# A post-norm decoder layer on eight cores: unsplit first units, and the last sums of two layers multiplied by column halves

## The chip, the cores and the metric

The kernel runs on one Trainium2 chip, on 8 of its cores, each with its own sequence; the cores exchange nothing. The metric is the device time in microseconds (us) of the slowest core; times of a kernel are medians over runs.

## The reference

One decoder layer on a batch of 8 sequences of 128 tokens with 512 features, in float32. Cut to what matters:

```python
def attn(x):                                   # 32 heads of 128
    q, k, v = split(silu(x @ qkv_w.T))         # 4096 features each
    y = (q @ k.T * decay[head, i, j]) @ v      # decay is zero above the diagonal; in blocks in the original
    y = y * rsqrt(mean(y * y, all heads) + 1e-5) * norm_w
    return (sigmoid(x @ gate_w.T) * y) @ out_w.T

def cross(x, ctx):                             # 32 query heads, 8 key and value heads
    q, k, v = rope(x @ Wq), rope(ctx @ Wk), ctx @ Wv
    s = where(mask == 0, -1e9, q @ k.T / sqrt(128))
    return softmax(s) @ v @ Wo

def ffn(x):                                    # integer weights, hidden width 1376
    return (silu(x @ Wg.T * sg) * (x @ Wu.T * su)) @ Wd.T * sd

x = layernorm(x + attn(x))
x = layernorm(x + cross(x, ctx))
x = layernorm(x + ffn(x))                      # (x - mean) / sqrt(var + 1e-5), no weights
```

## The kernel before

**Units and the ring.** All weights are cut into units of 512 input rows by 512 columns (1,024 KB; the last parts of the FFN are narrower). `UNITS` is their order: in group g of the attention (four heads) q, k, v, gate and, from group 1 on, the output weights of group g - 1; then the first cross keys, the last attention output, both cross values, the cross queries qx with the cross outputs outx four places behind them, and at the end gate and up of the FFN in three parts and three down units. SyncE issues their loads in this order into a ring of eight slots; the load of unit n waits until unit n - 8 has been multiplied. The first two units are loaded in four pieces, the next two in two. Between units SyncE issues the small loads: the constants (identity for the turns) after unit 1, `norm_w` after unit 3, positions and rotary table in `ANGLES_GROUP`, mask and FFN scales in `MASK_GROUP`, the context in `CONTEXT_GROUP`.

**Split and whole units.** TensorE multiplies float32 in two slow passes. So most units are split: ScalarE copies half a unit (128 partitions by 1,024) to a rounded high part `w_hi` (L415), VectorE subtracts it to give the low part `w_lo` (L661, in the place of the raw weights), and TensorE forms x_hi·w_hi, x_hi·w_lo and x_lo·w_hi: twelve products of 512 columns to a unit (L999). Units in `WHOLE` skip the split; their raw floats are multiplied, which shows as eight passes of 512 columns. ScalarE and VectorE split ahead of TensorE: `ahead(name)` in their programs makes all halves up to `hi_until` or `lo_until` of that unit, at that place in the engine's order. The order on each engine is written out by hand, with semaphore waits.

**A group of the attention.** TensorE: q(g), the turn (transpose through the identity, L1052) of z(g - 1), k(g), turn of q, v(g), turn of k, gate(g), the scores (L1074), out(g - 1) into the bank `acc`, then `times_v`, probs times v into the bank `y_ps` (L1086). ScalarE: squares of y_ps (L441, for the norm over all heads), silu of q, k, v, a tanh for the gate, y_hi, and halves of weights between them: after the tanh `ahead(("out", g - 1))`, then the squares of that group. VectorE: z = (gate + 1)·y_ps (L685) as soon as the squares are done, y = turned z times `nw`, y_lo, the copy k_t of the turned keys (L785), probs = scores·decay (L794), and halves of weights. The angles for the rotation are picked from the table at `ANGLES_GROUP`. The attention ends in x_res = acc·rms_inv + x_res (L848) and a layer norm.

**The cross layer's end.** After the last queries TensorE turns the softmaxed probs, multiplies them with the values into y_ps (L1172; ScalarE copies the turned probs to `p_t` first, L436), and ScalarE copies y_ps to `yx_full` for whole outputs. The outputs 4 to 7 run behind each other into `acc`. ScalarE makes halves of the first FFN units between these copies. After output 7 come two products on zeros (`keep_clock`), VectorE's x_res = acc + x_res (L917), statistics, aggregate, centring (`centre`), the turn of x (`turn_x(2)`, which waits for `centred`), one more product on zeros, and the first product of the FFN.

**The FFN's end.** The three down units go into `acc` (`down(n)`, the last one with 352 rows: nine products); VectorE then does x_res = acc·scale + x_res (L960), statistics, centring, and the final scaling, and SyncE stores x_res in one transfer.

Of the kernel before, what the change touches and what calls it, by code (L numbers as in the profile page):

```python
# [53 lines left out]
ANGLES_GROUP, MASK_GROUP, CONTEXT_GROUP = 3, 4, 5  # L54
# [24 lines left out]
def _turns():  # L79
# [7 lines left out]
    for i in range(1, GROUPS + 2):  # L87
# [4 lines left out]
        if i == 4:  # L92
# [18 lines left out]
WHOLE = {UNIT[name] for name in (("q", 0), ("k", 0), ("out", GROUPS - 1), ("outx", 0), ("outx", 1), ("outx", 6),  # L111
# [6 lines left out]
          2: [slice(0, 2), slice(2, 4)], 3: [slice(0, 2), slice(2, 4)]}  # L118

# [51 lines left out]
def build(nc, x_t, x_rows, ctx_t, pos, mask, weights, ffn_weights, ffn_scales, norm_w, decay, rope_table, consts, out):  # L171
# [62 lines left out]
    stats = sb("stats", [P, 6])  # L234
# [28 lines left out]
    y_ps = nc.alloc_psum_tensor("y_ps", [P, DIM], FP32)  # L263

# [41 lines left out]
    normed = sem("normed")  # L306
    angles_scaled = sem("angles_scaled")
# [48 lines left out]
    with nc.Block() as block:  # L356

        @block.sync
        def _(sp):
# [17 lines left out]
            load_unit(2)  # L377
            load_unit(3)
            sp.dma_start(nw[:, :], norm_w).then_inc(norm_w_in, 16)
            for n in range(4, len(UNITS)):  # L380
                load_unit(n)
                kind, g = UNITS[n]
                if (kind, g) == ("q", ANGLES_GROUP):
                    sp.dma_start(pos_i[:, :], pos.partition_broadcast(P)).then_inc(pos_in, 16)
                    sp.dma_start(table[:, :, :], rope_table).then_inc(table_in, 16)
# [9 lines left out]
            sp.wait_ge(normed, 3)  # L395
            sp.dma_start(out, x_res[:, :]).then_inc(stored, 16)
            sp.wait_ge(stored, 16)
# [7 lines left out]
        def _(act):  # L405
# [80 lines left out]
            for g in range(GROUPS):  # L486
# [19 lines left out]
                ahead(("gate", g))  # L506
# [7 lines left out]
                if g >= 1:  # L514
                    ahead(("out", g - 1))
# [128 lines left out]
        def _(dve):  # L644
# [73 lines left out]

            def centre(n):

                link(nc.vector.bn_stats(stats[:, :], x_res[:, :]))  # L721
                nc.vector.bn_aggr(mean_var[:, :], stats[:, :]).then_inc(var_done, 1)
                dve.wait_ge(var_done, n + 1)
                nc.vector.tensor_scalar(x_res[:, :], x_res[:, :], mean_var[:, 0:1], None, ALU.subtract)\
                    .then_inc(centred, 1)
# [3 lines left out]
                dve.wait_ge(centred, n)  # L729
# [38 lines left out]
            for g in range(GROUPS):  # L768
                if g >= 1:
                    gate_y(g - 1)  # L770
                ahead(("q", g))
                if g >= 1:
# [4 lines left out]
                else:  # L777
                    dve.wait_ge(norm_w_in, 16)
                    link(nc.vector.tensor_scalar(nw[:, :], nw[:, :], 0.5, None, ALU.mult))
# [6 lines left out]
                ahead(("gate", g))  # L786
# [9 lines left out]
                if g >= 1:  # L796
                    ahead(("out", g - 1))
# [545 lines left out]
```

## Time and profile before

| what | us |
|---|---|
| median of 3 runs (279.28, 277.76, 279.48) | 279.28 |
| the profiled execution | 279.38 |
| its span on core 0, the slowest | 277.6 |
| spans of the other seven cores | 272.8 to 274.7 |

On core 0 TensorE is busy in 257.3 us (93% of the span), VectorE in 218.0, ScalarE in 196.8, and the DMA queue of the weights takes 77.8% of sixteen DMA engines' time. The page's slices of the span show how this is spread: after the first tenth TensorE is at nine tenths nearly all along, with dips in the last sixth, and its granted clock leaves full speed in one place, near a quarter of the span; DMA is at nine tenths in the first half and falls off in the second. Times in rows count from the start of the span. A row of a timeline has the start, the length, the engine, the line, the operation and its tiles, how many instructions are joined in it, and in brackets the idle time before it with what ended that. In a row of a chain of waits the start and the length stand first too.

### The profile page before, as it was taken

The page shows a single profiled execution, that of the slowest core. Times are in us where ns is not written, and L with a number is a line of the kernel's source. Part 1 is how long each engine was busy: PE and PEld are TensorE (multiplying, and loading weights), DVE is VectorE, ACT ScalarE, POOL GpSimd, SP SyncE. Part 2 cuts the span into 40 slices and gives each one's busy share as a digit, 9 for nine tenths or more (in the row PEclk, how much of TensorE's full clock was granted, in tenths as well). Part 3 has the DMA queues.
Part 4 walks back from the last instruction along what each step waited for, and adds up shares of the span by engine and source line. Part 5 has one row for each costly group of instructions (what it writes and reads, how often), then busy time and mean ns, then how long its engine had stood idle before and what let it go on. Part 6 is the DMA issues. An engine that isn't in the chain of part 4 may idle for free.

```text
span 277.6 us, 3455 instructions; the slowest of 8 cores (272.8 to 277.6 us)
## 1 busy us (share of the span) xinstructions
PE 257.3 (93%) x1206; PEld 196.9 (71%) x1206; DVE 218.0 (79%) x289; ACT 196.8 (71%) x339; POOL 0.4 (0%) x5
## 2 busy tenths in 40 slices
PE   5768699998899999999999999989999999999991
PEld 3337588887688888888888765757677777358980
DVE  2016699994988988889995787999899994679944
ACT  6746887875887968879896667477897446949630
POOL 0000000000000000000000000000000000000000
PEclk9999999999799999999999999999999999999998
DMA  6999999899999999999999869947476766373001
GB/s 67 313 299 319 346 342 347 286 265 340 337 332 342 344 354 353 321 328 341 341 352 326 299 182 386 334 166 302 152 214 243 254 240 218 109 297 113 2 0 38
DMA packets 12545, 73.19 MB, mean 264 GB/s; under 512 B 1648, under 2 KB 2032, under 8 KB 4592
## 3 DMA queue, kind: packets, MB, share of 16 engines
q1 hardware_dynamic: 12528, 72.97, 77.8%
q8 instruction: 10, 0.16, 0.3%
q14 instruction: 7, 0.06, 0.1%
HBM read 72.70 MB, written 0.26 MB: 263 GB/s over the span
## 4 chain that ended last, share of the span: by engine, by line
PE 71%; DMA 13%; ACT 5%; DVE 4%; SPq 3%; issue 2%; ACTq 0%
PE proj L999 39%; PE acc L999 17%; DMA raw<-weights 13%; PE turned_ps L1052 6%; ACT w_hi L415 3%; SPq L371 2%; PE y_ps L1172 2%; PE scores_ps L1157 2%; PE y_ps L1086 2%; PE scores_ps L1074 2%; ACT pb L570 1%; DVE w_lo L661 1%; DVE stats L721 1%; DVE z L685 1%; DVE neg_max L873 0%
## 5 line engine op out<-in xcount | busy, mean ns | idle before, releaser
L661 DVE TENSOR_TENSOR w_lo<-raw,w_hi 128x1024 fp32r<-128x1024 f32 (+2 forms) x120 | 138.8, 1201 | 20.0 <-ACT w_hi L415 19.8
L415 ACT ACTIVATE w_hi<-raw 128x1024 fp32r<-128x1024 f32 (+2 forms) x120 | 119.2, 1038 | 17.4 <-DMA raw<-weights 16.7
L999 PE MATMUL proj<-w_hi,x_hi 128*128 128x512 f32 (+1 forms) x172 | 73.7, 428 | 2.2 <-DVE w_lo L661 2.2
L999 PE MATMUL proj<-w_lo,x_hi 128*128 128x512 f32 (+1 forms) x172 | 67.3, 391 | 0.0
L999 PE MATMUL proj<-w_hi,x_lo 128*128 128x512 f32 (+1 forms) x172 | 53.1, 390 | 0.0
L999 PEld LDWEIGHTS proj<-w_hi,x_hi 128*128 128x128 f32 x172 | 32.8, 191 | 9.5 <-issue 2.6
L999 PEld LDWEIGHTS proj<-w_lo,x_hi 128*128 128x128 f32 x172 | 32.9, 191 | 6.8 <-issue 1.7
L999 PEld LDWEIGHTS proj<-w_hi,x_lo 128*128 128x128 f32 x172 | 32.5, 189 | 7.1
L570 ACT ACTIVATE pb<-pb,neg_max 128x128 f32<-128x128 f32 x32 | 12.5, 391 | 10.1 <-DVE neg_max L873 10.1
L999 PE MATMUL proj<-raw,x_raw 128*128 128x512 f32 x24 | 13.3, 704 | 4.1 <-DMA raw<-weights 3.1
L999 PE MATMUL acc<-raw,yx_full 128*128 128x512 f32 x32 | 14.6, 593 | 0.0
L999 PEld LDWEIGHTS proj<-raw,x_raw 128*128 128x128 f32 x24 | 5.2, 227 | 11.5 <-issue 11.0
L685 DVE SCALAR_TENSOR_TENSOR z<-gate,y_ps 128x512 f32<-128x512 f32 x8 | 5.5, 688 | 8.0 <-ACT squares L441 8.0
L999 PE MATMUL acc<-w_hi,y_hi 128*128 128x512 f32 x28 | 11.5, 412 | 0.0
L999 PE MATMUL acc<-w_lo,y_hi 128*128 128x512 f32 x28 | 10.9, 391 | 0.0
L1086 PE MATMUL y_ps<-v_sb,probs 128*128 128x128 f32 x64 | 8.5, 276 | 2.3 <-DVE probs L794 2.3
L1086 PEld LDWEIGHTS y_ps<-v_sb,probs 128*128 128x128 f32 x64 | 8.2, 191 | 2.9 <-DVE probs L794 2.5
L999 PEld LDWEIGHTS acc<-raw,yx_full 128*128 128x128 f32 x32 | 5.8, 190 | 5.7 <-issue 5.3
L1157 PEld LDWEIGHTS scores_ps<-kx_t,qx_t 128*128 128x128 f32 x64 | 8.3, 191 | 2.1 <-ACT qx_t L436 1.1
L441 ACT ACTIVATE squares<-y_ps 128x512 f32<-128x512 f32 x8 | 4.7, 592 | 7.0 <-PE y_ps L1086 7.0
L1157 PE MATMUL scores_ps<-kx_t,qx_t 128*128 128x128 f32 x64 | 8.5, 276 | 0.7 <-ACT qx_t L436 0.7
L1172 PE MATMUL y_ps<-p_t,vx 128*128 128x512 f32 x16 | 8.4, 605 | 0.6 <-ACT p_t L436 0.5
(136 smaller groups left out, 346.7 us busy)
## 6 DMA issues: line engine op xcount, KB each, us to landing
raw<-weights SPq DMA_DIRECT2D x56, 1024.0 KB, 10.6
raw<-ffn_weights SPq DMA_DIRECT2D x6, 1024.0 KB, 5.8
raw<-weights SPq DMA_DIRECT2D x8, 256.0 KB, 7.9
raw<-weights SPq DMA_DIRECT2D x4, 512.0 KB, 12.3
raw<-ffn_weights SPq DMA_DIRECT2D x2, 704.0 KB, 4.6
raw<-ffn_weights SPq DMA_DIRECT2D x1, 768.0 KB, 4.1
x_raw<-x_t SPq DMA_DIRECT2D x1, 256.0 KB, 2.9
table<-rope_table SPq DMA_DIRECT2D x1, 256.0 KB, 19.9
```

The costliest lines, as they stand in the source:

```text
L371: sp.dma_start(dst, src).then_inc(piece_in[n][j] if n in PIECES else raw_in[n % RING], 16)
L415: nc.scalar.activation(dst, src, ACT.Copy).then_inc(hi_done, 1)
L441: nc.scalar.activation(squares[:, :], y_ps[:, :], ACT.Square, accum_out=sq_sums[:, g:g + 1])\
L570: last = nc.scalar.activation(pb[i % 2][:, h, :], pb[i % 2][:, h, :], ACT.Exp, bias=neg_max[i % 2][:, h:h + 1], accum_out=row_sum[i % 2][: ...
L661: nc.vector.tensor_tensor(slot_rows(w_lo, n, rows), src, slot_rows(w_hi, n, rows).bitcast(FP32), ALU.subtract).then_inc(lo_done, 1)
L685: nc.vector.scalar_tensor_tensor(out=z[:, :], in0=gate[:, :], scalar=1.0, in1=y_ps[:, :], op0=ALU.add, op1=ALU.mult).then_inc(gated, 1)
L999: ins = nc.tensor.matmul(bank, left, right, start=(first and m == 0), stop=(last and m == len(high + low) - 1))
L1052: last = nc.tensor.transpose(turned_bank(name)[0:source.shape[-1], c, :], source, ident)
L1074: last = nc.tensor.matmul(scores_ps[:, h, :], k_t[:, h, :], q_t[:, h, :], start=True, stop=True)
L1086: last = nc.tensor.matmul(y_ps[:, cols], probs[:, h, :], v_sb[:, cols], start=True, stop=True)
L1157: last = nc.tensor.matmul(scores_ps[:, h, :], qx_t[:, h, :], kx_t[:, i, :], start=True, stop=True)
L1172: nc.tensor.matmul(y_ps[:, :], vx[:, i, :], p_t[:, :, :], start=True, stop=True).then_inc(y_done, 1)
```

## The change

- Units v0 and gate0 join `WHOLE`.
- The constants' wait on TensorE moves from behind q0 to behind k0, with one for x_hi; nine instead of four products on zeros stand at TensorE's start. VectorE no longer takes w_lo halves ahead of the first probs, and scales `norm_w` in group 1; its load stands behind q1's.
- Positions and table, mask and scales, and context are loaded in groups 5, 6 and 7 instead of 3, 4 and 5, and used there.
- On ScalarE one half of the weights after the tanh moves behind the squares (groups 1 to 6).
- ScalarE copies the last turned probs ahead of the first FFN halves, of which there is then one more ahead of the last yx_full.
- The last cross output and the last down unit are multiplied by column halves (256 columns each) into two banks of their own, scores_ps and y_ps. `acc` holds the sum of the other units. VectorE adds acc, then each half as it is done, with statistics by halves; in the cross norm centring is by halves too and each half's turn waits for its half.
- The two products on zeros go into the bank of the first FFN unit; the one behind the turn of x goes.
- The final scaling and the store are by halves.

The diff, cut to its core:

```diff
-ANGLES_GROUP, MASK_GROUP, CONTEXT_GROUP = 3, 4, 5
+ANGLES_GROUP, MASK_GROUP, CONTEXT_GROUP = 5, 6, 7
-WHOLE = {UNIT[name] for name in (("q", 0), ("k", 0), ("out", GROUPS - 1), ...
+WHOLE = {UNIT[name] for name in (("q", 0), ("k", 0), ("v", 0), ("gate", 0), ("out", GROUPS - 1), ...
+COLUMN_HALVES = [slice(0, DIM // 2), slice(DIM // 2, DIM)]
+COLUMN_PARTS = {1: COLUMN_HALVES, 2: COLUMN_HALVES, 3: [slice(0, DIM)]}
...
+    sides = [scores_ps[:, 0:2, :].rearrange("p h c -> p (h c)"), y_ps[:, 0:DIM // 2]]
...
@@ ScalarE
-                    ahead(("out", g - 1))
+                    ahead(("out", g - 1), 1 if g < GROUPS - 1 else 0)
...
-            ahead(("outx", rest), 1)
             probs_turned(last_g)
-            ahead(("outx", rest + 1), 1)
+            up_to(2 * (FFN_START + 1))
             yx_hi_of(last_g)
             ahead(("outx", rest + 1))
@@ VectorE
+            def add_sides(last_unit, add):
+                link(add(x_res[:, :], acc[:, :]))
+                for side, cols in enumerate(COLUMN_HALVES):
+                    if side == 0:
+                        dve.wait_ge(first_side_done, 1 if last_unit[0] == "outx" else 2)
+                    else:
+                        wait_used(dve, last_unit)
+                    add(x_res[:, cols], sides[side]).then_inc(side_read, 1)
+                    dve.wait_ge(side_read, 2 * (last_unit[0] == "f_down") + side + 1)
+                    last = statistics(side, cols)
...
+                for cols in COLUMN_PARTS[n]:
+                    nc.vector.tensor_scalar(x_res[:, cols], x_res[:, cols], mean_var[:, 0:1], None, ALU.subtract)\
+                        .then_inc(centred, 1)
...
-                ahead(("gate", g))
+                if g >= 1:
+                    ahead(("gate", g))
...
-                if g >= 1:
-                    ahead(("out", g - 1))
+                ahead(("out", g - 1) if g >= 1 else ("gate", g))
...
@@ TensorE
+            def by_columns(n, operand, rows_of=lambda k: P):
+                x, xh, xl = operand
+                for side, cols in zip(sides, COLUMN_HALVES):
+                    pairs = []
+                    for h in (0, 1):
...
+                            hi, lo, full = (slot_rows(t, n, rows)[some, k - rows.start, cols]
+                                            for t in (w_hi, w_lo, whole))
...
+                    for m, (h, left, right) in enumerate(pairs):
...
+                        last = nc.tensor.matmul(side, left, right, start=(m == 0), stop=(m == len(pairs) - 1))
+                    if cols is COLUMN_HALVES[0]:
+                        last.then_inc(first_side_done, 1)
+                last.then_inc(unit_used, 1)
...
-                pe.wait_ge(centred, n)
-                turn(("x_a", n), blocks(x_res)[0:2])
-                turn(("x_b", n), blocks(x_res)[2:4])
+                for part in (0, 1):
+                    pe.wait_ge(centred, 2 * n - 1 + part)
+                    turn((("x_a", "x_b")[part], n), blocks(x_res)[2 * part:2 * part + 2])
...
-            keep_clock(2, squares)
+            keep_clock(2, squares, bank_of(("f_gate", 0)))
             turn_x(2)
-            keep_clock(1, squares)
```

VectorE's order at the opening, from the first x_lo on (the lines of w_lo are the weight subtractions). Before:

```order
5 L746 TENSOR_TENSOR x_lo<-x_raw,x_hi 128x512
6 L661 TENSOR_TENSOR w_lo<-raw,w_hi 128x1024 x2
7 L779 TENSOR_SCALAR nw<-nw 128x32
8 L661 TENSOR_TENSOR w_lo<-raw,w_hi 128x1024 x2
9 L785 COPY k_t<-turned_ps 128x512
10 L661 TENSOR_TENSOR w_lo<-raw,w_hi 128x1024 x2
11 L794 TENSOR_TENSOR probs<-scores_ps,decay_sb 128x512
```

With the change:

```order
5 L779 TENSOR_TENSOR x_lo<-x_raw,x_hi 128x512
6 L818 COPY k_t<-turned_ps 128x512
7 L828 TENSOR_TENSOR probs<-scores_ps,decay_sb 128x512
8 L670 TENSOR_TENSOR w_lo<-raw,w_hi 128x1024 x2
9 L694 SCALAR_TENSOR_TENSOR z<-gate,y_ps 128x512
10 L670 TENSOR_TENSOR w_lo<-raw,w_hi 128x1024 x2
11 L807 TENSOR_SCALAR nw<-nw 128x32
```

The four subtractions of v0 and gate0 are gone, the first two that are left stand behind probs, and the scaling of nw stands behind z.

ScalarE's order at the end of the cross layer, from the copy of the last but one product with the values on (yx_full, p_t as above; w_hi are halves of the first three FFN units). Before:

```order
152 L562 ACTIVATE yx_full_113<-y_ps 128x512
153 L415 ACTIVATE w_hi<-raw 128x1024 x3
154 L436 ACTIVATE p_t<-turned_ps 128x512
155 L415 ACTIVATE w_hi<-raw 128x1024 x2
156 L562 ACTIVATE yx_full_114<-y_ps 128x512
157 L415 ACTIVATE w_hi<-raw 128x1024
158 L604 ACT_TABLE_LOAD
```

With the change:

```order
150 L572 ACTIVATE yx_full_113<-y_ps 128x512
151 L446 ACTIVATE p_t<-turned_ps 128x512
152 L425 ACTIVATE w_hi<-raw 128x1024 x2
153 L572 ACTIVATE yx_full_114<-y_ps 128x512
154 L425 ACTIVATE w_hi<-raw 128x1024 x4
155 L613 ACT_TABLE_LOAD
```

The copy p_t stands ahead of the halves that it stood behind, and four of the six halves stand behind the second yx_full.

VectorE's order at the norm behind the last cross output. Before:

```order
185 L661 TENSOR_TENSOR w_lo<-raw,w_hi 128x1024 x4
186 L917 TENSOR_TENSOR x_res<-acc,x_res 128x512
187 L721 BN_STATS stats<-x_res 128x6
188 L722 BN_AGGR mean_var<-stats 128x2
189 L724 TENSOR_SCALAR x_res<-x_res,mean_var 128x512
190 L726 TENSOR_SCALAR var_eps<-mean_var 128x1
```

With the change:

```order
183 L670 TENSOR_TENSOR w_lo<-raw,w_hi 128x1024 x4
184 L950 TENSOR_TENSOR x_res<-acc,x_res 128x512
185 L950 TENSOR_TENSOR x_res<-scores_ps,x_res 128x256
186 L729 BN_STATS stats<-x_res 128x6
187 L950 TENSOR_TENSOR x_res<-y_ps,x_res 128x256
188 L729 BN_STATS stats<-x_res 128x6
189 L754 BN_AGGR mean_var<-stats 128x2
190 L757 TENSOR_SCALAR x_res<-x_res,mean_var 128x256 x2
191 L759 TENSOR_SCALAR var_eps<-mean_var 128x1
```

One add and one statistics have become three adds and two statistics, and the centring two of half the width.

## Rows read from the trace of the kernel before

**Rows 1.** List of cores: span and mean granted TensorE clock.
```profile
core 0: 277.6 us, clock 0.990
core 6: 274.7 us, clock 0.990
```

**Rows 2.** Chain of waits, core 0: start, us, engine, tile, line, instructions.
```profile
35.30 2.76 PE proj L999 x12
71.71 4.03 PE proj L999 x12
```

**Rows 3.** Two windows: us, busy of PE, PEld, DVE, ACT, POOL; PEclk, DMA share, GB/s.
```profile
34.90:48.00 13.10, 13.10 (x69) 11.00 (x68) 13.10 (x14) 10.68 (x14) 0.00 (x0) 1.00 0.99 343
72.00:74.00 2.00, 2.00 (x6) 1.59 (x5) 2.00 (x3) 1.37 (x3) 0.00 (x0) 0.50 0.94 336
```

**Rows 4.** Timeline of core 0, group 2.
```profile
46.02 1.06 ACT L415 ACTIVATE w_hi<-raw 128x1024 fp32r<-128x1024 f32 x1 [1.03 <-DMA raw<-weights]
...
49.57 0.58 ACT L441 ACTIVATE squares<-y_ps 128x512 f32<-128x512 f32 x1
...
51.56 0.60 PE L1052 MATMUL turned_ps<-cst,z 128*128 128x128 f32 x4
```

**Rows 5.** Timeline of core 0 around 68 us.
```profile
65.10 1.06 ACT L415 ACTIVATE w_hi<-raw 128x1024 fp32r<-128x1024 f32 x1 [4.21 <-DMA raw<-weights]
...
69.28 0.58 ACT L441 ACTIVATE squares<-y_ps 128x512 f32<-128x512 f32 x1
...
70.72 0.99 PE L1052 MATMUL turned_ps<-cst,z 128*128 128x128 f32 x4 [2.13 <-DVE z L685]
```

**Rows 6.** Timeline of VectorE at L848: core 2, then core 0.
```profile
159.88 0.75 DVE L848 SCALAR_TENSOR_TENSOR x_res<-acc,rms_inv,x_res 128x512 f32<-128x512 f32 x1 [0.54 <-PE acc L999]
163.48 0.75 DVE L848 SCALAR_TENSOR_TENSOR x_res<-acc,rms_inv,x_res 128x512 f32<-128x512 f32 x1 [0.56 <-PE acc L999]
```

**Rows 7.** Timeline of core 0, the opening.
```profile
14.99 3.67 PE L999 MATMUL proj<-raw,x_raw 128*128 128x512 f32 x8 [0.73 <-issue]
...
18.25 1.06 ACT L415 ACTIVATE w_hi<-raw 128x1024 fp32r<-128x1024 f32 x1 [3.35 <-DMA raw<-weights]
...
26.84 2.01 ACT L415 ACTIVATE w_hi<-raw 128x1024 fp32r<-128x1024 f32 x2 [1.94 <-DMA raw<-weights]
...
31.86 0.48 PE L999 MATMUL proj<-w_hi,x_hi 128*128 128x512 f32 x1
```

**Rows 8.** Timeline of core 0, group 1.
```profile
37.40 0.62 ACT L451 ACTIVATE y_hi<-y 128x512 fp32r<-128x512 f32 x1
...
41.47 0.48 PE L999 MATMUL proj<-w_hi,x_hi 128*128 128x512 f32 x1
```

**Rows 9.** Timeline of core 0, the end of the cross layer.
```profile
234.56 2.94 ACT L415 ACTIVATE w_hi<-raw 128x1024 fp32r<-128x1024 int32 x3
...
238.03 1.13 PE L1172 MATMUL y_ps<-p_t,vx 128*128 128x512 f32 x2 [0.49 <-ACT p_t L436]
...
244.35 0.69 DVE L917 TENSOR_TENSOR x_res<-acc,x_res 128x512 f32<-128x512 f32 x1 [4.08 <-PE acc L999]
...
246.56 0.66 PE L1052 MATMUL turned_ps<-cst,x_res 128*128 128x128 f32 x4 [0.53 <-DVE x_res L724]
...
247.52 0.79 PE L999 MATMUL proj<-w_hi,x_hi 128*128 128x512 f32 x1
```

**Rows 10.** The page's DMA issues: KB each, us from issue to landing.
```profile
table<-rope_table SPq DMA_DIRECT2D x1, 256.0 KB, 19.9
```

**Rows 11.** Core 0: one row of the chain of waits, then timeline of the end.
```profile
259.41 3.85 PE proj L999 x24
...
265.21 0.68 DVE L935 TENSOR_TENSOR mid_lo<-turned_ps,mid_hi 128x512 fp32r<-128x512 f32 x1
...
266.53 0.48 PE L999 MATMUL acc<-w_hi,mid_hi 128*128 128x512 f32 x1
...
271.62 0.75 DVE L960 SCALAR_TENSOR_TENSOR x_res<-acc,scales,x_res 128x512 f32<-128x512 f32 x1 [3.62 <-PE acc L999]
272.41 0.69 DVE L721 BATCH_NORM_STATS2 stats<-x_res 128x6 f32<-128x512 f32 x1
```

More of the change, by code:

```diff
@@ L392, in _ @@
                     sp.dma_start(x_res[:, :], x_rows).then_inc(res_in, 16)
[L395 to L397 removed]
+            for c, cols in enumerate(COLUMN_HALVES):
+                sp.wait_ge(normed, 3 + c)
+                sp.dma_start(out[:, cols], x_res[:, cols]).then_inc(stored, 16)
+            sp.wait_ge(stored, 32)
         @block.gpsimd
@@ L728, in centre @@
                 newton_step(var_eps[:, :])
-                dve.wait_ge(centred, n)
+                dve.wait_ge(centred, sum(len(COLUMN_PARTS[m]) for m in range(1, n + 1)))
             def x_lo_of(n):
@@ L1024, in project @@
                     last.then_inc(unit_used, 1)
+            def by_columns(n, operand, rows_of=lambda k: P):
+                x, xh, xl = operand
+                count = unit_shape(n)[0]
+                for side, cols in zip(sides, COLUMN_HALVES):
+                    pairs = []
+                    for h in (0, 1):
+                        rows = halves(n)[h]
+                        high, low = [], []
+                        for k in range(rows.start, rows.stop):
+                            some = slice(0, rows_of(k))
+                            whole = w_cast if n >= FFN_START else raw
+                            hi, lo, full = (slot_rows(t, n, rows)[some, k - rows.start, cols]
+                                            for t in (w_hi, w_lo, whole))
+                            if n in WHOLE:
+                                high.append((h, x[some, k, :], full))
+                            else:
+                                high += [(h, xh[some, k, :], hi), (h, xh[some, k, :], lo)]
+                                low.append((h, xl[some, k, :], hi))
+                        pairs += high + low
+                    waited = -1
+                    for m, (h, left, right) in enumerate(pairs):
+                        if h > waited:
+                            wait_unit(n, h)
+                            waited = h
+                        last = nc.tensor.matmul(side, left, right, start=(m == 0), stop=(m == len(pairs) - 1))
+                    if cols is COLUMN_HALVES[0]:
+                        last.then_inc(first_side_done, 1)
+                last.then_inc(unit_used, 1)
             def output(name, half=None):
@@ L1038, in output @@
                 y_parts = (yx_full[g % len(yx_full)] if cross else y, hi[g % len(hi)], lo[g % len(lo)])
+                if cross and g == GROUPS - 1:
+                    pe.wait_ge(scores_capped, GROUPS)
+                    by_columns(n, y_parts)
+                    return
                 for h in (0, 1) if half is None else (half,):
                     wait_unit(n, h)
-                    last = products(acc[:, :], n, h, y_parts, g == 0 and h == 0, g == GROUPS - 1 and h == 1)
+                    last = products(acc[:, :], n, h, y_parts, g == 0 and h == 0,
+                                    g == GROUPS - (2 if cross else 1) and h == 1)
                 if half != 0:
@@ L1231, in down @@
                 parts, rows_of = (None, mid_hi[n], mid_lo[n]), lambda k: min(P, F_WIDTHS[n] - k * P)
+                if n == F_PARTS - 1:
+                    pe.wait_ge(side_read, 2)
+                    by_columns(unit, parts, rows_of)
+                    return
                 for h in range(2):
                     wait_unit(unit, h)
-                    last = products(acc[:, :], unit, h, parts, n == 0 and h == 0, n == F_PARTS - 1 and h == 1, rows_of)
+                    last = products(acc[:, :], unit, h, parts, n == 0 and h == 0, n == F_PARTS - 2 and h == 1, rows_of)
                 last.then_inc(unit_used, 1)
```

66 lines of the change are left out of this document (40 added, 26 removed).

## The prediction

> **What bounds the kernel now.** I read the list of cores first. The reported time is the slowest core's, and core 0 needs 277.6 us where the next, core 6, needs 274.7 [rows 1]. Then the chain of waits: its long stretches are TensorE's own multiplies, a split unit of twelve products taking 2.76 us [rows 2], so past the opening TensorE hardly rests, and a gain must come from where it does. The windows say what stands just behind it: in 34.9 to 48.0 us the DMA engines are at 0.99 with 343 GB/s, so a unit of 1,024 KB, 1.05 MB, needs 3.06 us [rows 3], little less than TensorE's 3.41 (17.0 for the five units between the turn of z at 51.56 and the point, 2.13 before 70.72, where TensorE wanted the next one [rows 4, 5]). VectorE is busy throughout that window. Last I read the timelines of three places: the opening, a stall of core 0 near 70 us, and the two norms at the end.
>
> The stall is what makes core 0 late. At 65.10 ScalarE gets a weight half for which it waited 4.21 us; behind that copy stand the tanh, two more copies and the squares, so the squares run at 69.28, and TensorE, idle for 2.13, turns z at 70.72 [rows 5]. After this gap the granted clock is 0.50 in 72 to 74 us, the level of 1.2 GHz [rows 3]. The next unit takes 4.03 instead of 2.76 [rows 2], and the turn itself, 0.99 [rows 5], about twice its usual time: 1.27 and 0.5 make 1.8 us. Core 2 has no such stall and adds its attention sum into x_res at 159.88, core 0 at 163.48 [rows 6].
>
> **The opening.** Units v0 and gate0 are no longer split: TensorE multiplies the raw floats, eight passes in 3.67 us [rows 7], about 0.43 a pass and 3.44 a unit. That is 0.7 more on TensorE for each unit, but no copy and no subtraction lie between landing and product. The first half of v0 had landed by 18.25 [rows 7]. So v0 runs from 18.25 to 21.7, k's turn and gate0 to 25.6 and the scores, eight short passes, to 26.5; probs (0.7) no longer stands behind two subtractions on VectorE, and its product with v ends near 28.2. The next unit, q1, lands at 26.84 [rows 7]; copy (1.06) and subtraction (1.2) of its first half make 29.1, against the present start at 31.86 [rows 7]. That is 2.7 us. The nine warming products and the later wait for the constants add nothing here, since v0 waits for its landing; without that cover they would be worth at most the same wait again.
>
> The 2.7 us don't all survive, because the units behind land no earlier. In group 1, y_hi stands behind two copies of a unit that has just landed, and starts at 37.40 as before [rows 8]. From it the subtraction y_lo and a first weight subtraction (0.6 + 0.7 + 1.2) let gate1 start near 40.0 instead of 41.47 [rows 8]: 1.5 us. In group 2 the copy at 46.02 has waited for its landing [rows 4]. The squares come at 49.57, behind that copy, the tanh and two more copies (3.55 in all [rows 4]); one of the copies, 1.06, moves behind the squares, which then run at 48.5. With 1.44 from squares to turn (69.28 to 70.72 [rows 5]), z can turn at 50.0, against 51.56 [rows 4]: again 1.5. VectorE, without a break in that window [rows 3], gains only some 0.5 by taking y_lo up at once. Between 0.5 and 1.5 I take 1.1, as two of three limits are at the upper end: the turn at 50.4.
>
> At the stall two edits help. The table and the positions (256 and 64 KB) no longer stand ahead of the half that landed at 65.10; at 343 GB/s they are 0.95 us, so 64.1. And the squares need one copy less: copy, tanh, copy are 3.55 - 1.06 = 2.5, and 1.44 more make a turn at 68.0. TensorE wants it at 68.6 - 1.1 = 67.5. A gap of 0.5 is left; gaps of that size stand in this trace without a slow clock behind them (0.49 at 238.03 [rows 9]). Core 0 gains 70.72 - 68.0 = 2.7 and the 1.8 of slow clock, 4.5: to 159.0 instead of 163.48. The cores without a stall gain 1.1 alone. Core 2 comes to 158.8, and core 6, whose span is 2.9 below core 0's (so near 160.6 at this point), to 159.5. The slowest core gains 163.5 - 159.5 = **4.0**. The bounds are 1.1 (the stall stays in another place) and 6.6 (2.7 pass whole, and 2.1 and 1.8 of the stall go).
>
> The Trainium skill, HBM Reference, Specifications, says that the two cores of a domain share its bandwidth, about 358 GB/s each when both stream; the trace has 343 with the DMA engines at 0.99 [rows 3]. By that rule nothing in the opening brings bytes sooner, and the sum there is what the landings leave, 1.1 on a core without a stall.
>
> The angles, the mask and the context go to groups 5, 6 and 7 with the same instructions. The table needs 19.9 us to land [rows 10] and is wanted nearly two groups (33 us) after its issue, so I count them at nothing; if supply is short there too, that cover is gone and the stall of 2.1 and 1.8 comes back.
>
> **The end of the cross outputs.** ScalarE now copies p_t ahead of the FFN's weight halves. Three halves (2.94 from 234.56) stand before it now, and TensorE waits 0.49 at 238.03 [rows 9]; this goes, 0.5. The last output's eight passes become sixteen of half the width, the same 3.44. VectorE adds acc and the first side under the second side's products. From the add to the turn are 2.21 now (244.35 to 246.56 [rows 9]); its add and statistics, 0.79 and 0.73 at 512 columns (spacing and length of [rows 11]), go to 256. Half would be 0.38, no gain 0.75; I take 0.45, since a start cost stays, and 0.2 off the centring: 2.21 - 0.3 - 0.3 - 0.2 = 1.4.
>
> But the halves that p_t overtook are late. The second FFN unit's two copies now follow the second yx_full (its product from 237.5, two passes and 0.6 for the copy: 239.0) and end at 241.0; VectorE's subtraction of it ends at 242.2, where VectorE was idle from 240.3 (4.08 before 244.35 [rows 9]). The three adds and two statistics behind it (0.72 + 4 x 0.45), aggregate and half a centring (0.5) end at 245.3. TensorE's products end near 243.4, and the two warming products (four passes of 0.43) at 245.1. So the turn of x starts at 245.3 instead of 246.56: 1.2. The warming product between turn and FFN goes, and the first FFN product follows the turn by 0.75 instead of 0.96 [rows 9]: 1.4 in all. If the subtraction had no such lateness, 1.6; if TensorE waited for all of it in sequence, 0.5.
>
> VectorE lets less through. Its stream of subtractions in the FFN starts only 0.6 earlier, and the second down unit waits for mid_lo (265.21 + 0.68 [rows 11]), which is that much earlier: 265.3, where TensorE started at 266.5. So **1.2** reach the down units, between 0.6 and 1.4.
>
> **The last norm.** Nine products of 512 columns become eighteen of 256. Twenty-four of 352 columns take 3.85, 0.160 each [rows 11]; by columns 256 need 0.12, so 2.16 against 2.07 (nine of 0.23). The other bound is 0.23 as at 512 columns, when the weight load is not hidden, 4.14. The row of 352 is the nearest, so plus 0.1. Behind the last product add and statistics fall from 1.52 to 0.95, minus 0.57. Scaling and store in halves move the end by under 0.2 either way, counted as nothing: **0.5** in all, between -1.5 and 0.7.
>
> The Trainium skill, TensorE: Matmul & The Clock Gate, Back-to-back issue gap, says that in a stream of weight loads and products both set the spacing. Each product here has a load of its own, and by this rule the eighteen would tend to the 4.14 rather than to 2.16.
>
> **Sum.** The profiled execution took 279.38, 0.1 above the median of 279.28. Minus 4.0, 1.2 and 0.5 this is **273.7**.
>
> **Rivals.** *All of the opening passes.* If units land as early as TensorE wants, 279.38 - 6.6 - 1.7 = 271.1. For it: a unit is supplied in 3.06 and used in 3.41. Against it: the wait at 46.02. Chance 0.12.
> *The stall comes back.* TensorE is 1.1 nearer to the landings, and the table stands in group 5's stream: 279.38 - 1.1 - 1.7 = 276.6. For it: a lone core's landing decides, as at 65.10. Against it: one copy less ahead of the squares. Chance 0.18.
> *Slower.* ScalarE starves in two further groups, with gaps of over 2 us and the slow clock behind each, 3.9 a time: 276.6 + 7.8 = 284.4. It decides from the point where halves land 2 us after ScalarE wants them in three groups of one core; the trace shows one. Chance 0.03.
> *The sides don't pay.* Loads show (plus 2.0) and the first norm keeps only p_t's 0.5: 279.38 - 4.0 - 0.5 + 1.5 = 276.4. This is the rule of the issue gap. Chance 0.06.
>
> **How the numbers follow.** The forecast, 272.2 to 275.4, keeps 0.61. Of 1%, 2.8 us, a measurement of this kernel can just tell; faster is under 276.6, which takes the forecast, the first rival, half of the second and most of the fourth: 0.86. The same holds 0.11, slower 0.03. The range 271.2 to 276.8 leaves out half of the first rival, part of the second and the slower one.
>
> **What would show it.** z's turn in group 2 near 50.4; no gap over 1 us near 68; x_res added by 159.5 on every core; the first FFN product 0.75 after the turn; a spacing of 0.12 in the last unit. Wrong would be a gap at 101 us with a clock of 0.50 behind it, the turn of x later than 2 us after the last output, or 0.2 a product in the last unit.

## The result, and the profile after

The changed kernel takes 292.87 us (median of five runs, 291.51 to 293.21) against 279.28 before: 1.0476 times as long, with an interval of 1.0427 to 1.0525. The forecast was 273.7, faster. The list of cores of the changed kernel (span and mean granted clock) shows that no single core is late any more; all of them are, at a lower clock. The profiled execution took 291.6 us.

```profile
core 0: 289.5 us, clock 0.891
core 1: 289.8 us, clock 0.892
core 2: 287.4 us, clock 0.894
...
core 7: 288.3 us, clock 0.894
```

The rows of before were at 0.990 with 277.6 and 274.7 us [rows 1]. The slices of the profile's page, which shows core 1, say where the clock is lost: from the third slice to the 24th it stands at eight tenths (40 slices of the span; TensorE's busy share above, its granted clock below).

```profile
PE   7989899999999999999999999999999999999992
...
PEclk9988888888888888888888889999999999999998
```

Windows of core 0 give its ends (columns as in [rows 3]):

```profile
12.00:13.00 1.00, 1.00 (x4) 0.51 (x3) 0.00 (x0) 0.74 (x2) 0.00 (x0) 1.00 1.04 396
13.00:14.00 1.00, 1.00 (x3) 0.44 (x2) 0.00 (x0) 0.17 (x1) 0.00 (x0) 0.86 1.01 332
14.00:15.00 1.00, 1.00 (x3) 0.42 (x2) 0.00 (x0) 0.00 (x0) 0.00 (x0) 0.81 1.09 291
100.00:101.00 1.00, 1.00 (x7) 0.87 (x6) 0.57 (x1) 1.00 (x2) 0.00 (x0) 0.81 1.14 328
172.00:173.00 1.00, 1.00 (x6) 0.82 (x5) 0.80 (x2) 1.00 (x2) 0.00 (x0) 0.84 0.06 16
173.00:174.00 1.00, 1.00 (x5) 0.66 (x4) 0.96 (x2) 1.00 (x2) 0.00 (x0) 1.00 0.66 131
```

From 1.00 (2.4 GHz) the clock falls in the fourteenth microsecond to 0.81, a level between 2.4 and 1.2 GHz, and returns in the 173rd. The mean of 0.86 between 13 and 14 us means 0.74 us at 0.81, so it fell at 13.26; the 0.84 between 172 and 173 likewise puts the return at 172.84: 159.6 us. On the eight cores it fell between 12.6 and 13.7. In this stretch a split unit takes 3.15 us, where it took 2.76 [rows 2]; two rows of the chain of waits of core 0 (start, us):

```profile
50.33 3.16 PE proj L1033 x12
54.01 3.15 PE proj L1033 x12
```

The attention's sum goes into x_res at 177.16 on core 0, 163.48 before [rows 6]. So the whole loss lies ahead of the cross layer, in the place where the prediction had put its largest gain.

The 0.81 comes over cores 0 and 1, 2 and 3, 4 and 5, 6 and 7 together, and not in every execution: in the five of the changed kernel 17 of 20 pairs had it, and the pairs without it ended after 269.9 to 275.1 us. Beside each median below stands how many pairs had it (mean clock of the span under 0.95). Of the kernel before, 6 of the 152 pairs that ran beside the experiments had it, in three executions of 312 to 313 us.

### The profile page after: what moved, and what is told of

The parts are those of the page before. It is cut to its first block, busy times and chain, and to the rows that moved or that the text cites. A ratio compares the mean times of both kernels' runs of the same rounds, so it can differ in the third digit from the quotient of the medians.

```text
span 289.8 us, 3501 instructions; the slowest of 8 cores (287.4 to 289.8 us)
## 1 busy us (share of the span) xinstructions
PE 278.4 (96%) x1223; PEld 216.7 (75%) x1223; DVE 216.4 (75%) x294; ACT 192.0 (66%) x335; POOL 0.4 (0%) x5
## 4 chain that ended last, share of the span: by engine, by line
PE 82%; DVE 7%; DMA 4%; ACT 3%; SPq 2%; issue 1%; DVEq 0%; ACTq 0%
PE proj L1033 48%; PE acc L1033 15%; PE turned_ps L1122 7%; DMA raw<-weights 4%; PE y_ps L1156 3%; PE scores_ps L1144 3%; DVE w_lo L670 2%; PE scores_ps L1228 2%; PE y_ps L1243 2%; ACT w_hi L425 2%; SPq L381 2%; ACT pb L580 1%; DVE neg_max L906 1%; DVE x_res L950 1%; DVE pb L912 0%
## 5 line engine op out<-in xcount | busy, mean ns | idle before, releaser
L670 DVE TENSOR_TENSOR w_lo<-raw,w_hi 128x1024 fp32r<-128x1024 f32 (+2 forms) x116 | 134.0, 1202 | 4.3 <-ACT w_hi L425 4.3
L425 ACT ACTIVATE w_hi<-raw 128x1024 fp32r<-128x1024 f32 (+2 forms) x116 | 113.8, 1037 | 6.6 <-DMA raw<-weights 5.9
L1033 PEld LDWEIGHTS proj<-w_hi,x_hi 128*128 128x128 f32 x164 | 34.4, 210 | 6.9 <-issue 1.9
L818 DVE COPY k_t<-turned_ps 128x512 f32<-128x512 f32 x8 | 5.5, 691 | 25.4 <-PE turned_ps L1122 25.4
L1033 PE MATMUL proj<-raw,x_raw 128*128 128x512 f32 x40 | 20.3, 659 | 2.3 <-DMA raw<-weights 2.0
L1033 PEld LDWEIGHTS proj<-raw,x_raw 128*128 128x128 f32 x40 | 7.9, 206 | 11.9 <-issue 7.7
L828 DVE TENSOR_TENSOR probs<-scores_ps,decay_sb 128x512 f32<-128x512 f32 x8 | 5.5, 690 | 11.7 <-PE scores_ps L1144 11.6
L1033 PE MATMUL acc<-raw,yx_full 128*128 128x512 f32 x24 | 11.1, 592 | 0.0
L442 ACT ACTIVATE v_sb<-proj 128x512 f32<-128x512 f32 x8 | 4.8, 598 | 9.4 <-PE proj L1033 9.4
L1144 PEld LDWEIGHTS scores_ps<-q_t,k_t 128*128 128x128 f32 x64 | 9.9, 222 | 1.2 <-issue 0.6
```

Of the source, the lines that this page charges most:

```text
L425: nc.scalar.activation(dst, src, ACT.Copy).then_inc(hi_done, 1)
L670: nc.vector.tensor_tensor(slot_rows(w_lo, n, rows), src, slot_rows(w_hi, n, rows).bitcast(FP32), ALU.subtract).then_inc(lo_done, 1)
L818: nc.vector.tensor_copy(k_t[:, :, :], turned_bank(("k", g))[:, :, :]).then_inc(turned_free(("k", g)), 1)
L1033: ins = nc.tensor.matmul(bank, left, right, start=(first and m == 0), stop=(last and m == len(high + low) - 1))
L1144: last = nc.tensor.matmul(scores_ps[:, h, :], k_t[:, h, :], q_t[:, h, :], start=True, stop=True)
```

## The experiments

The first question was what brings the 0.81. The theory: the nine products on zeros (18 passes) keep TensorE busy from 1.46 to 7.99 us, so the first real unit begins at full clock (timeline of core 0):

```profile
1.46 6.53 PE L1162 MATMUL y_ps<-squares 128*128 128x256 f32 x18 [1.46 <-DVE squares L773]
```

Rows of core 3, before and then changed, show what this does to q0 and the start of k0: in the kernel before seven passes of 512 columns in 4.94 us, begun at half clock, in the changed kernel eleven in 5.00.

```profile
8.56 4.94 PE L999 MATMUL proj<-raw,x_raw 128*128 128x512 f32 x7 [3.33 <-DMA raw<-weights]
```

```profile
8.30 5.00 PE L1033 MATMUL proj<-raw,x_raw 128*128 128x512 f32 x11
```

The windows of core 3 between 9 and 11 us give 0.50 before and 1.00 with the change:

```profile
9.00:11.00 2.00, 2.00 (x3) 0.67 (x2) 0.00 (x0) 1.98 (x8) 0.00 (x0) 0.50 1.06 402
```

```profile
9.00:11.00 2.00, 2.00 (x6) 0.93 (x6) 0.00 (x0) 2.00 (x11) 0.00 (x0) 1.00 1.06 408
```

The clock column alone misleads in the first microseconds. On core 0 of the kernel before it reads 1.00 in the same window, though three products fill it there as on core 3:

```profile
9.00:11.00 2.00, 2.00 (x3) 0.67 (x2) 0.00 (x0) 1.98 (x10) 0.00 (x0) 1.00 1.06 400
```

So what follows goes by the starts of q0's passes: 0.85 us apart is half clock, 0.43 full. In the kernel before all eight cores have passes 0.85 apart, with the change none has.

Rivals to this theory were the two more raw units, and the waits moved behind k0.

**Four products on zeros in the changed kernel.**

```diff
-            keep_clock(9, squares, width=DIM // 2)
+            keep_clock(4, squares, width=DIM // 2)
```

> The changed kernel with four instead of nine products on zeros at TensorE's start, all else as changed. Warm start theory: in the changed kernel the nine products bring every core into q0 at full clock, all cores multiply dense from 8.9 us on, and at 13.3 us the granted clock falls to 0.81 for 159.6 us; with four, q0 begins at 0.50 as before, no stretch at 0.81 follows, and the time is 268 to 275 us. Raw units theory: the long run of raw float units at full clock (now four units of eight passes) brings the 0.81, only later, near 18 to 25 us: about 291 us. Moved waits theory: q0 and k0 without the pause between them bring it: about 291 us.

276.16 us against 277.73, ratio 0.9943 (0.9919 to 0.9967); 1 pair of 40 at 0.81. The whole loss is gone with five small products, and the rest of the change is worth 0.6%, above the 268 to 275 that were expected.

**Nine products on zeros in the kernel before.**

```diff
-            keep_clock(4, squares, DIM // 2)
+            keep_clock(9, squares, DIM // 2)
```

> The kernel before with nine instead of four products on zeros at TensorE's start, nothing else. Warm start theory: q0 runs at full clock on all cores and the granted clock falls to 0.81 near 13 us for some 160 us: 290 to 296 us. Raw units theory and moved waits theory: no stretch at 0.81, 276 to 280 us.

294.97 us (median of seven), with 13 of 28 pairs at 0.81, in six of the seven executions; the one without took 276.69. The pairs at 0.81 ended after 290.6 to 294.2, the others after 271.7 to 275.9. The five products alone bring it. They bring the early full clock, too: q0's eight passes take 3.60 to 3.67 us on all eight cores. Core 0, before and with nine products:

```profile
8.35 5.91 PE L999 MATMUL proj<-raw,x_raw 128*128 128x512 f32 x8 [3.12 <-DMA raw<-weights]
```

```profile
8.26 3.67 PE L999 MATMUL proj<-raw,x_raw 128*128 128x512 f32 x8 [1.24 <-DMA raw<-weights]
```

**v0 and gate0 split again, nine products.**

```diff
-... ("k", 0), ("v", 0), ("gate", 0), ("out", GROUPS - 1), ...
+... ("k", 0), ("out", GROUPS - 1), ...
```

> The changed kernel with v0 and gate0 split again (four halves of copies and subtractions come back), nine products on zeros kept. Warm start theory: 0.81 from near 13 us for some 160 us as in the changed kernel, 290 to 294 us. Raw units theory: no stretch at 0.81, about 275 us. Moved waits theory: as warm start.

293.60 us, 1.0560 (1.0522 to 1.0598); 19 of 20 pairs. The two more raw units are not needed for it; in the changed kernel, too, the clock falls at 13.26, while v0 begins only at 17.25.

**The waits ahead of k0 again, nine products.**

```diff
                 project(("q", g), x_parts)
+                if g == 0:
+                    pe.wait_ge(consts_in, 16)
+                    pe.wait_ge(x_hi_done, 1)
+                    pe.wait_ge(x_lo_done, 1)
...
                 project(("k", g), x_parts)
-                if g == 0:
-                    pe.wait_ge(consts_in, 16)
-                    pe.wait_ge(x_hi_done, 1)
-                    pe.wait_ge(x_lo_done, 1)
```

> The changed kernel with the waits for the constants, x_hi and x_lo ahead of k0, where the kernel before had those for the constants and x_lo; nine products on zeros kept. Warm start theory: 0.81 as in the changed kernel, 289 to 294 us. Moved waits theory: the pause between q0 and k0 comes back and no stretch at 0.81 follows, 270 to 276 us. Raw units theory: 289 to 294 us.

294.03 us (median of six), 13 of 24 pairs; one execution without took 277.06. A wait between q0 and k0 does not keep the 0.81 away; the share of pairs is lower, as it is in the kernel before with nine products, which has such a wait too.

**Four products on zeros and five on x.**

```diff
-            keep_clock(9, squares, width=DIM // 2)
+            keep_clock(4, squares, width=DIM // 2)
             pe.wait_ge(x_in, 16)
+            for _ in range(5):
+                nc.tensor.matmul(y_ps[:, 0:DIM // 2], x_raw[:, 0, :],
+                                 x_raw[:, 0:2, :].rearrange("p k c -> p (k c)"), start=True, stop=True)
```

> The changed kernel with nine products at the start, but only the first four on zeros and five on the values of x. Its output is the same. Dense start theory: what counts is that q0 and k0 run at full clock on all cores from about 9 us: 0.81 for 160 us on most cores, 290 to 295 us. Step theory: it is the step from products on zeros to products on data that brings the 0.81; with data ahead of q0 it stays away: 270 to 277 us.

291.34 us, 1.0491 (1.0455 to 1.0528); 11 of 16 pairs. A step from zeros to data isn't the reason. The clock even falls earlier here, on core 0 at the end of the ninth microsecond, 2 us into q0, which begins sooner (timeline, then windows):

```profile
4.76 2.32 PE L1171 MATMUL y_ps<-x_raw 128*128 128x256 f32 x10
6.91 4.20 PE L1033 MATMUL proj<-raw,x_raw 128*128 128x512 f32 x8
```

```profile
8.00:9.00 1.00, 1.00 (x3) 0.38 (x2) 0.00 (x0) 1.00 (x7) 0.00 (x0) 0.99 0.89 66
9.00:10.00 1.00, 1.00 (x3) 0.22 (x2) 0.00 (x0) 1.00 (x7) 0.00 (x0) 0.81 0.95 115
```

So what goes with the 0.81 is multiplying at full clock from the first microseconds on. In the five profiled executions with nine products no pass of q0 starts 0.85 us after the one before it, on any of the 40 cores, and 15 of 20 pairs have the 0.81. In the nine with four products 66 of 72 cores have two or more such gaps, and none of 36 pairs has it. Early full clock is not enough by itself, as 5 of the 20 pairs kept clear of the 0.81. In the version with four products all eight cores run a part of q0 at half clock; core 1 is at 1.00 in the later windows:

```profile
9.00:11.00 2.00, 2.00 (x4) 0.86 (x3) 0.00 (x0) 2.00 (x11) 0.00 (x0) 0.56 1.07 372
...
30.00:32.00 2.00, 2.00 (x10) 1.64 (x9) 1.67 (x3) 1.92 (x2) 0.00 (x0) 1.00 1.07 369
100.00:101.00 1.00, 1.00 (x6) 0.84 (x5) 0.69 (x1) 1.00 (x3) 0.00 (x0) 1.00 1.01 385
```

The second question was where the 4.0 us of the opening went once the clock was out of the way. With four products the cores add the attention's sum into x_res between 156.64 and 162.78 us, the middle one at 159.7; before it was 158.57 to 163.48, and 159.94. The start of group 0 is faster as forecast, group 1 gives most of it back: in the middle of the cores probs start 2.9 us earlier in group 0, 0.5 in group 1 and 0.7 in group 2. On core 1 it all goes: its starts of probs in groups 0, 1 and 2 were 27.70, 45.29 and 61.33 before and 26.72, 46.58 and 62.11 here. VectorE's first three probs on core 0, before and with four products:

```profile
30.21 0.68 DVE L794 TENSOR_TENSOR probs<-scores_ps,decay_sb 128x512 f32<-128x512 f32 x1
46.62 0.68 DVE L794 TENSOR_TENSOR probs<-scores_ps,decay_sb 128x512 f32<-128x512 f32 x1
62.37 0.68 DVE L794 TENSOR_TENSOR probs<-scores_ps,decay_sb 128x512 f32<-128x512 f32 x1
```

```profile
26.46 0.69 DVE L828 TENSOR_TENSOR probs<-scores_ps,decay_sb 128x512 f32<-128x512 f32 x1 [3.63 <-PE scores_ps L1144]
43.82 0.68 DVE L828 TENSOR_TENSOR probs<-scores_ps,decay_sb 128x512 f32<-128x512 f32 x1
59.25 0.69 DVE L828 TENSOR_TENSOR probs<-scores_ps,decay_sb 128x512 f32<-128x512 f32 x1
```

Core 0 keeps its lead to the end (156.64); it is the best of the eight here. On core 1 ScalarE waits for landings throughout group 1 (timeline of the version with four products):

```profile
26.80 2.01 ACT L425 ACTIVATE w_hi<-raw 128x1024 fp32r<-128x1024 f32 x2 [4.25 <-DMA raw<-weights]
30.08 2.01 ACT L425 ACTIVATE w_hi<-raw 128x1024 fp32r<-128x1024 f32 x2 [0.21 <-DMA raw<-weights]
32.81 2.01 ACT L425 ACTIVATE w_hi<-raw 128x1024 fp32r<-128x1024 f32 x2 [0.72 <-DMA raw<-weights]
...
42.43 1.06 ACT L425 ACTIVATE w_hi<-raw 128x1024 fp32r<-128x1024 f32 x1 [1.21 <-DMA raw<-weights]
```

And a stall as in [rows 5] is not gone; it stands later, where the small loads now are. On core 4 ScalarE waits 2.41 for a half at 133.05, and the turn of z 1.65:

```profile
133.05 1.06 ACT L425 ACTIVATE w_hi<-raw 128x1024 fp32r<-128x1024 f32 x1 [2.41 <-DMA raw<-weights]
...
135.44 0.59 ACT L451 ACTIVATE squares<-y_ps 128x512 f32<-128x512 f32 x1
...
138.31 0.66 PE L1122 MATMUL turned_ps<-cst,z 128*128 128x128 f32 x4 [1.65 <-DVE z L694]
```

**Small loads in groups 3 to 5 again, four products.**

```diff
-ANGLES_GROUP, MASK_GROUP, CONTEXT_GROUP = 5, 6, 7
+ANGLES_GROUP, MASK_GROUP, CONTEXT_GROUP = 3, 4, 5
```

> The changed kernel with four products on zeros at the start, and with angles, mask and context loaded and used in groups 3, 4 and 5 as in the kernel before. Supply theory: with four products on zeros the attention still ends no earlier than before, since its units land at some 340 GB/s until about 155 us whatever TensorE does; the small loads only choose where the wait stands. The waits near 136 and 150 us go, waits near 65 us come back, and the time stays within 1 us of the 276.2 of the kernel with the loads in groups 5 to 7. Late loads theory: the loads in groups 5 to 7 took the opening's gain back: 272.5 to 274.5 us.

275.15 us against 278.08, 0.9904 (0.9882 to 0.9927); no pair of 16 at 0.81. The middle core reaches x_res at 159.9, the last at 161.03. The time is 1.01 us below the version with the loads in groups 5 to 7, measured on another chip. In its one trace TensorE waits up to 1.14, 1.53, 1.65 and 1.81 us on four cores between 120 us and the attention's end; in the trace here no wait in that stretch is over 0.17. The slowest core comes 1.75 earlier for it (161.03 against 162.78), the middle one does not. It is the lowest median of the study, though not to be told from the next two kernels.

**v0 and gate0 split again, four products.** The same edit as above, on four products.

> The changed kernel with four products on zeros at the start and with v0 and gate0 split again. Supply theory: probs of group 0 come some 3 us later than with the raw units, probs of group 2 by less than 0.5 us, and the time is 275.5 to 277 us, as with the raw units. The prediction's step on the opening: 1.1 us of the raw units' gain stay to the end on every core: 277.3 us or more.

275.40 us, 0.9918 (0.9892 to 0.9944), no pair of 16. The time lies 0.1 below the range of the supply theory, and its first point missed: probs of group 0 run at 24.36 to 28.04 us, the same as with raw units (25.19 to 27.02), where 3 us more were expected. So the earlier probs do not need the raw units. VectorE's order, which the split units keep, has a part in them: TensorE's wait for probs on core 0 falls from 2.26 us to 0.78 (before, then here). The rest lies ahead of the scores, and which of the moved waits and loads brings it was not tried apart.

```profile
30.95 1.16 PE L1086 MATMUL y_ps<-v_sb,probs 128*128 128x128 f32 x8 [2.26 <-DVE probs L794]
```

```profile
26.78 1.16 PE L1156 MATMUL y_ps<-v_sb,probs 128*128 128x128 f32 x8 [0.78 <-DVE probs L828]
```

**1.05 MB more in the stream** (on the version with the loads in groups 3 to 5).

```diff
+                if (kind, g) == ("k", 1):
+                    sp.dma_start(vx.rearrange("p h d -> p (h d)"), weights[0, :, 0:1024]).then_inc(extra_in, 16)
+                    sp.dma_start(kx_t.rearrange("p h d -> p (h d)"), weights[0, :, 1024:2048]).then_inc(extra_in, 16)
```

> The kernel with four products on zeros and the small loads in groups 3 to 5, and with two loads of 512 KB more in the stream behind k of group 1, into tiles that are written again later (what is computed stays the same). In the middle of the eight cores that kernel adds the attention's sum into x_res at 159.9 us. Supply theory (up to the attention's end units land only just in time): 1.05 MB at 340 GB/s are 3.1 us, and the middle core comes to 162.5 to 163.2. TensorE theory (the stream has room, 0.3 us a unit, and TensorE's own work sets the end): the delay is used up within ten units, and the middle core comes to 160.0 to 160.6.

The middle core reaches x_res at 162.25, 2.4 later than the 159.9 without. The slowest moves by 3.7, from 161.03 to 164.74, and the time is 279.62. Probs of group 1 run at 48.05 to 51.15, where they ran at 45.25 to 47.42: about 3 us later at once. Neither theory is quite right: in the middle three quarters of the delay stay, and a quarter is made up over the groups behind. There is a rival for a part of it: on seven cores the gap brings a stretch at 0.50 between 35.7 and 46.2 us. Core 5 has no such stretch, and it is 2.1 later all the same (without, then with the 1.05 MB):

```profile
159.82 0.75 DVE L881 SCALAR_TENSOR_TENSOR x_res<-acc,rms_inv,x_res 128x512 f32<-128x512 f32 x1 [0.54 <-PE acc L1033]
```

```profile
161.92 0.75 DVE L886 SCALAR_TENSOR_TENSOR x_res<-acc,rms_inv,x_res 128x512 f32<-128x512 f32 x1 [0.54 <-PE acc L1038]
```

So bytes early in the stream set most of the attention's end; what the slower clock adds on the other cores was not measured apart.

**Both: small loads in groups 3 to 5, v0 and gate0 split, four products.** The two edits above together.

> The changed kernel with four products on zeros, the small loads in groups 3 to 5, and v0 and gate0 split: what is left of the change are VectorE's order at the opening, ScalarE's one half behind the squares, p_t ahead of the FFN's halves and the sums by column halves. Supply theory: 1.74 us less than the kernel before behind the attention and at most 1 us in it, 275 to 276.3 us. Raw units theory: slower than with the raw units (275.15) by a us or more.

275.76 us, 0.9919 (0.9890 to 0.9948), no pair of 32. Not to be told from either alone.

The third question was the end. From the start of the add that ends the attention to the end of the final scaling, all eight cores take the same: 111.65 to 111.75 before, 109.92 to 109.99 with four products. That gain of 1.74 had been forecast as 1.2 and 0.5. The last rows of it on core 0, before and with four products, which count from the 163.48 of [rows 6] and from 156.64:

```profile
274.58 0.55 DVE L717 TENSOR_SCALAR x_res<-x_res,inv,newton 128x512 f32<-128x512 f32 x1
```

```profile
265.87 0.73 DVE L726 TENSOR_SCALAR x_res<-x_res,inv,newton 128x256 f32<-128x256 f32 x2
```

One part was undone at a time, on the version with four products, each in one execution and read on its eight cores.

**p_t behind the FFN's halves again.**

```diff
+            ahead(("outx", rest), 1)
             probs_turned(last_g)
-            up_to(2 * (FFN_START + 1))
+            ahead(("outx", rest + 1), 1)
```

> The changed kernel with four products on zeros, and with ScalarE's order at the end of the cross outputs as in the kernel before (three halves of the FFN ahead of p_t). From the add that ends the attention to the end of the final scaling, all cores take 109.95 us with p_t ahead and 111.7 in the kernel before. The prediction's step: undoing this alone costs 0.5, so 110.4 to 110.5. Rival: without p_t ahead the halves are where they were, VectorE has no late subtraction, and the two add up to nothing: 109.9 to 110.0.

110.51 to 110.62, so p_t ahead gives 0.60.

**The last down unit over all columns.**

```diff
-                if n == F_PARTS - 1:
-                    pe.wait_ge(side_read, 2)
-                    by_columns(unit, parts, rows_of)
-                    return
...
-            add_sides(("f_down", F_PARTS - 1), ...)
+            wait_used(dve, ("f_down", F_PARTS - 1))
+            link(nc.vector.scalar_tensor_tensor(out=x_res[:, :], in0=acc[:, :], scalar=scales[:, 2:3], in1=x_res[:, :],
+                                                op0=ALU.mult, op1=ALU.add))
```

> The changed kernel with four products on zeros, and with the last down unit multiplied over all 512 columns into acc again, one add, one statistics (scaling and store stay by halves). From the add that ends the attention to the end of the final scaling 109.95 us with the halves. The prediction's step: 0.5 more, 110.4 to 110.5. Loads theory (each product of 256 columns has a weight load of its own that shows): 1.5 less, about 108.5.

110.34 to 110.42: the halves give 0.42. The loads of the weights don't show. The timeline of the version with four products has a product of 256 columns every 0.12 us:

```profile
262.15 0.28 PE L1085 MATMUL y_ps<-w_hi,mid_hi 128*128 128x256 f32 x1
262.27 0.28 PE L1085 MATMUL y_ps<-w_lo,mid_hi 128*128 128x256 f32 x1
262.39 0.28 PE L1085 MATMUL y_ps<-w_hi,mid_hi 128*128 128x256 f32 x1
...
262.51 0.28 PE L1085 MATMUL y_ps<-w_lo,mid_hi 128*128 128x256 f32 x1
```

**The last cross output over all columns.** The same kind of edit in `output` and ahead of `centre(2)`.

> The changed kernel with four products on zeros, and with the last cross output multiplied over all 512 columns into acc again, one add, one statistics (centring stays by halves, p_t stays ahead). From the add that ends the attention to the end of the final scaling 109.95 us with the halves. The prediction's step: of the cross norm's 1.2 us, 0.5 are p_t's, so 0.7 more here: 110.6 to 110.7. Rival: VectorE's late subtraction is what the turn waits for, and the halves give nothing: 109.9 to 110.1.

110.26 to 110.34: the halves give 0.34, half of the 0.7 expected. The three parts, undone alone, make 1.36 of the 1.74. The other 0.38 were not tried apart; the left-out product on zeros behind the turn, the centring by halves and the final scaling by halves stand in that span too.

## Why the prediction was wrong

**The opening, 4.0 us.** The step that failed is one sentence: "The nine warming products and the later wait for the constants add nothing here". It looked at what the products delay, found a landing as their cover, and priced them at nothing. What they do is start q0 at full clock on all cores, and what came with it was 160 us at 0.81: 2.76 becomes 3.15 a unit. Against the forecast of 4.0 us gained, the time rose by 13.6. None of the rivals had it; the one called slower built its 284.4 on gaps and half clock, the opposite of what came. The Trainium skill, TensorE: Matmul & The Clock Gate, Seeing it yourself, tells of a third level, 13/16 of full clock (1.95 GHz), to which a peak-current limit takes a whole die once three of its cores multiply densely. The level agrees with the 0.81 here. By that rule as it stands the kernel before would be at this level as well, and 146 of its 152 pairs were not, so it does not tell nine products from four; it could still have been named as a rival.

**The opening without the clock's fall.** Here the step "Between 0.5 and 1.5 I take 1.1" failed, and 4.0 with it: the middle core gains 0.2 us with four products (159.94 to 159.7), the slowest of the profiled executions 0.7 (163.48 to 162.78), or 2.5 with the loads in groups 3 to 5 (161.03). Of the 4.0, 2.9 stood for the stall that makes core 0 late, and that belongs to one execution: in 35 others of the kernel before, those without the 0.81, the last core is core 0 five times, and never more than 1.8 us behind the next. Probs of group 0 were forecast to start at 26.5 and did on core 0 (26.46), but with v0 and gate0 split they start no later (26.03), so the raw units are not what it takes. z's turn in group 2, forecast at 50.4, lay at 48.56, 51.41 and 49.85 on cores 0, 1 and 4. What the sum missed is that landings bind through group 1: 1.05 MB more there delay the attention's end by 2.4 us, so work that TensorE, ScalarE and VectorE do sooner mostly waits. The part counted at nothing, the table's later place, brought a piece of the rival "The stall comes back", at 138 us instead of 101; behind its waits the clock is at 0.50 on core 6 alone, the slowest, from 153.7 on. That rival's 276.6 lies near the 276.16 by luck, as its sum has every core gain 1.1.

**The cross norm, 1.2, and the last norm, 0.5.** Together 1.74 against 1.7 forecast, and so close partly by luck, since the terms were sized less well: p_t gives 0.60 (forecast 0.5), the cross halves 0.34 (0.7), the down halves 0.42 (0.5), and 0.38 stay without an owner. The first FFN product was to follow the turn by 0.75; in the version with four products it follows by 0.96, as before, though the product on zeros between them is gone (turn, then first product):

```profile
238.56 0.70 PE L1122 MATMUL turned_ps<-cst,x_res 128*128 128x128 f32 x4
...
239.52 0.47 PE L1033 MATMUL proj<-w_hi,x_hi 128*128 128x512 f32 x1 [0.26 <-issue]
```

The spacing of 0.12 holds, though each product has a weight load of its own. This rules out "The sides don't pay", which rested on 4.14 us for the eighteen products; at this spacing they take 2.2.

**The sum.** 279.38 minus 1.74 would be 277.6 with no gain in the opening. The version with four products measures 276.16 against 277.73 on its chip, 1.57 less; with the small loads in groups 3 to 5 it is 275.15 against 278.08.

## What to carry to other kernels

Products that keep the clock up in idle time are not free on eight cores: look at the granted clock of every core over the whole span (in the first microseconds at the spacing of the products), and try them alone first; five small ones moved the time of either kernel by 15 to 17 us. Before an opening is made faster, put one more load into the stream: if the end moves by most of its transfer time, the engines' order there is worth little. Work behind the attention, where no engine waits for a landing any more, could be forecast part by part: the three parts tried came out 0.1 above to 0.4 below their estimates.

## What the runs showed of the hardware

A clock of 0.81 once begun lasts about as long in every profiled execution that has it: 159 to 164 us on the cores of five, also where a stretch at 0.50 lies in between, and then 1.00 returns while the work goes on. It can take up more: in five executions without a trace (three of the kernel before, one with v0 and gate0 split, one with the waits ahead of k0) the mean over the whole span is 0.80 to 0.84 on one pair or two, and these end after 303 to 311 us. It takes pairs of cores, not dies: with v0 and gate0 split and nine products, cores 4 and 5 ran free while 6 and 7 had it:

```profile
core 4: 271.7 us, clock 0.998
core 5: 271.8 us, clock 0.997
core 6: 291.3 us, clock 0.884
core 7: 288.9 us, clock 0.887
```

Here the Trainium skill, in the section named above, differs: it has the whole die taken and the level held as long as the load lasts; the measurement decides. Behind the stretch all eight cores of the changed kernel multiply on at 1.00, and of the kernel before 146 of 152 pairs run through without that fall. Which property of the early full-clock work brings the fall, the number of cores, their common start or the float32 passes, was not tried apart, nor why one pair falls and the next does not.
